# 226 rows in place of 256 in the last pair of row tiles of each attention head

**Trace summary.** The page is one execution under the profiler, slowest core; times in us unless marked ns, Lnnn a source line. Parts: engine busy times, 40 slices in busy tenths (PEclk is TensorE's granted clock), DMA queues, the critical chain, the costliest instruction groups (busy, mean ns, idle before and its releaser), DMA issues.

```text
span 1856.7 us, 30729 instructions
## 1 busy us (share of the span) xinstructions
PE 1745.5 (94%) x11805; PEld 1500.2 (81%) x11805; DVE 1245.1 (67%) x2366; ACT 908.2 (49%) x1468; POOL 432.3 (23%) x545
## 2 busy tenths in 40 slices
PE   4766999999999999999999999999999999999998
PEld 4665778888887888888888888887888888879777
DVE  7898865675856567668665665677557657675844
ACT  9996454454542445445433554455335446453221
POOL 3233130010381301001743010005621001036201
PEclk9998999999999999999999999999999999999899
DMA  3041552242310324224201332332114224241121
GB/s 126 2 130 69 209 160 89 95 129 89 114 39 22 105 76 142 95 75 132 67 23 59 108 125 81 106 116 75 35 30 131 87 82 146 85 139 43 42 89 64
DMA packets 63885, 168.62 MB, mean 91 GB/s; under 512 B 5957, under 2 KB 24250, under 8 KB 63735
## 3 DMA queue, kind: packets, MB, share of 16 engines
q10 hardware_dynamic: 23040, 102.41, 16.9%
q1 hardware_dynamic: 40700, 64.25, 10.8%
HBM read 145.04 MB, written 16.99 MB: 87 GB/s over the span
## 4 chain that ended last, share of the span: by engine, by line
PE 79%; DVE 10%; issue 4%; ACT 2%; DMA 1%; POOL 1%; DVEq 1%; SPq 0%; ACTq 0%; POOLq 0%
PE ps L1494 68%; PE ps L1716 9%; PE ps L1635 2%; DVE onehot L1055 1%; DVE prob L1248 1%; DVE CW L1088 1%; DVE PT_lo L1264 1%; DVE CW L1090 1%; DVE CW L1094 1%; POOL x L657 1%; DVE CW L1086 1%; ACT PT_hi L865 1%; DMA piece<-in_L_gnn_m_w_dram 1%; PE ps L1933 1%; DVEq L1078 0%
## 5 line engine op out<-in xcount | busy, mean ns | idle before, releaser
L865 ACT ACTIVATE PT_hi<-ps 128x512 fp32r<-128x512 f32 x400 | 238.4, 596 | 246.3 <-PE ps L1716 246.1
L1264 DVE TENSOR_TENSOR PT_lo<-ps,PT_hi 128x512 fp32r<-128x512 f32 x400 | 274.4, 687 | 49.8 <-ACT PT_hi L865 42.3
L847 ACT ACTIVATE prob<-prob,nmax 128x1250 f32<-128x1250 f32 x160 | 214.2, 1339 | 136.8 <-DVE nmax L1248 136.8
L1716 PE MATMUL ps<-ident,prob 128*128 128x128 f32 x1600 | 248.2, 278 | 12.2 <-DVE PT_lo L1264 12.0
L1248 DVE CUSTOM_DVE_ANT_0 prob<-ps,Lr 128x1250 f32<-128x1250 f32 x160 | 232.4, 1452 | 31.9 <-PE ps L1494 30.6
L1716 PEld LDWEIGHTS ps<-ident,prob 128*128 128x128 f32 x1600 | 181.9, 140 | 78.7 <-DVE PT_lo L1264 61.5
L1494 PE MATMUL ps<-PT_hi,v_hi 128*128 128x256 f32 x800 | 228.2, 285 | 1.2 <-DVE PT_lo L1264 1.2
L1494 PE MATMUL ps<-PT_lo,v_hi 128*128 128x256 f32 x800 | 226.1, 283 | 0.0
L1494 PE MATMUL ps<-PT_hi,v_lo 128*128 128x256 f32 x800 | 225.6, 282 | 0.0
L1494 PE MATMUL ps<-yT,wqk_hi 128*128 128x512 f32 (+1 forms) x768 | 213.0, 364 | 0.0
L1494 PE MATMUL ps<-k_hi,q_hi 128*128 128x512 f32 (+2 forms) x480 | 191.8, 400 | 0.5
(11 more groups left out here) (210 smaller groups left out, 3790.9 us busy)
## 6 DMA issues: line engine op xcount, KB each, us to landing
Lr<-l_table ACTq DMA_DIRECT2D x160, 625.0 KB, 3.9
piece<-in_L_gnn_m_w_dram SPq DMA_DIRECT2D x32, 256.0 KB, 2.7
w_table<-CW SPq DMA_DIRECT2D x5, 1250.0 KB, 8.2
prob<-w_table SPq DMA_DIRECT2D x10, 625.0 KB, 4.0
x<-in_x_dram SPq DMA_DIRECT2D x2, 2304.0 KB
CW<-CW SPq DMA_DIRECT2D x7, 625.0 KB
piece<-in_L_gnn_wo_dram SPq DMA_DIRECT2D x16, 256.0 KB, 4.8
piece<-in_L_gnn_wq_dram SPq DMA_DIRECT2D x15, 256.0 KB, 2.8
```

The costliest lines, as they stand in the source:

```text
L847: act.activation(buf, buf, ACT.Exp, bias=nmax[:, i % 4:i % 4 + 1], scale=-1.0, accum_out=prob[:, i % 3, N:N + 1]).then_inc(S["exped"], 1)
L865: act.activation(o, i, ACT.Copy).then_inc(S["pt_hi"], 1)
L1264: dve.tensor_tensor(lo, i, hi.bitcast(F32), ALU.subtract).then_inc(S["pt_split"], 1)
L1716: m = pe.transpose(bank(5 + n % 2, at * P, (at + 1) * P), prob[:, (NT * h + 2 * g + j) % 3, d * P:(d + 1) * P], ident[:])
```

**Old kernel.**

| what | value |
|---|---|
| time, median of 3 (lowest, highest) | 1860.27 us (1858.53, 1863.58) |
| the profiled execution's own time, and its span | 1858.52 us, 1856.7 us |
| TensorE matmul busy | 1745.5 us, 94% |
| VectorE busy | 1245.1 us, 67% |
| ScalarE busy | 908.2 us, 49% |
| chain that ended last, TensorE's share | 79% |
| matmuls of PT_hi and PT_lo with v | 2400, mean 282 to 285 ns |
| transposes of prob | 1600, mean 278 ns |
| mean granted TensorE clock | 0.991 |

**Computes.**

```python
N, D = x.shape                                # 1250, 512; NUM_HEADS = 4, Dh = 128
q = (x @ wq + bq).reshape(N, H, Dh) * Dh ** (-0.5)
k = (x @ wk + bk).reshape(N, H, Dh)
v = (x @ wv + bv).reshape(N, H, Dh)
scores = jnp.einsum('ehd,ehd->eh', q[src], k[dst])
ex = jnp.exp(scores - smax[src])
attn = ex / denom[src]
out = jax.ops.segment_sum(attn[:, :, None] * v[dst], src, num_segments=N)
x = x + out.reshape(N, D) @ wo + bo
```

**Change tried.** In the last pair of each head, the transposes of the second tile in rounds 3 and 4 take 98 rows of probabilities, so their results have 98 columns; the product with the values streams 226 columns and not 256; the two halves of its eviction, the projection of the second tile and the addition to x take as many columns or rows. Round 2, which mixes both tiles, stays as it was.

```diff
+        def pair(g):
+            return PAIR if g < GROUPS - 1 else P + LAST
...
             b = bank(5 + n % 2)
+            if r > 2 and n // 5 % GROUPS == GROUPS - 1:
+                j, d = ROUNDS[r][0]
+                return PT[:, d:d + 4, j * P:j * P + LAST], b.rearrange("p (d c) -> p d c", d=4)[:, :, 0:LAST]
...
-                    act.activation(oT_hi[:], bank(7, 0, PAIR), ACT.Copy).then_inc(S["o_hi"], 1)
+                    act.activation(oT_hi[:, 0:pair(g)], bank(7, 0, pair(g)), ACT.Copy).then_inc(S["o_hi"], 1)
...
-                    dve.tensor_tensor(oT_lo[:], bank(7, 0, PAIR), oT_hi[:].bitcast(F32), ALU.subtract).then_inc(S["o_split"], 1)
+                    dve.tensor_tensor(oT_lo[:, 0:pair(g)], bank(7, 0, pair(g)), oT_hi[:, 0:pair(g)].bitcast(F32), ALU.subtract).then_inc(S["o_split"], 1)
...
-                    dve.scalar_tensor_tensor(out=x[:, t, :], in0=bank(wo_bank(h, t)), scalar=rnorm[:, i % 8:i % 8 + 1], in1=x[:, t, :],
+                    n = P if t < NT - 1 else LAST
+                    dve.scalar_tensor_tensor(out=x[0:n, t, :], in0=bank(wo_bank(h, t))[0:n, :], scalar=rnorm[0:n, i % 8:i % 8 + 1], in1=x[0:n, t, :],
...
+                    rows = LAST if r > 2 and g == GROUPS - 1 else P
                     for at, (j, d) in enumerate(ROUNDS[r]):
-                        m = pe.transpose(bank(5 + n % 2, at * P, (at + 1) * P), prob[:, (NT * h + 2 * g + j) % 3, d * P:(d + 1) * P],
-                                         ident[:])
+                        m = pe.transpose(bank(5 + n % 2, at * P, at * P + rows), prob[0:rows, (NT * h + 2 * g + j) % 3, d * P:(d + 1) * P],
+                                         ident[0:rows, 0:rows])
...
-                        m = mm3(bank(7, 0, PAIR), v_hi[:, d, h * DH:(h + 1) * DH], v_lo[:, d, h * DH:(h + 1) * DH], PT_hi[:, d, :], PT_lo[:, d, :],
+                        m = mm3(bank(7, 0, pair(g)), v_hi[:, d, h * DH:(h + 1) * DH], v_lo[:, d, h * DH:(h + 1) * DH],
+                                PT_hi[:, d, 0:pair(g)], PT_lo[:, d, 0:pair(g)],
...
-                    cols = slice(j * P, (j + 1) * P)
-                    mm3(bank(b), oT_hi[:, cols], oT_lo[:, cols], wo_hi[:], wo_lo[:], True, True).then_inc(S["wo_ready"], 1)
+                    cols = slice(j * P, min((j + 1) * P, pair(g)))
+                    mm3(bank(b)[0:cols.stop - cols.start, :], oT_hi[:, cols], oT_lo[:, cols], wo_hi[:], wo_lo[:], True, True).then_inc(S["wo_ready"], 1)
```

**Effect.** Change in run time: -0.17%.

| | before | after |
|---|---|---|
| time, median of 22 runs each (lowest, highest) | 1860.05 us (1857.82, 1863.58) | 1857.11 us (1854.44, 1859.90) |
| ratio of after to before, 95% interval | | 0.9983 (0.9977 to 0.9990) |
| span of the profiled execution | 1856.7 us | 1856.5 us |
| start of the first masking (VectorE) | 230.68 us | 232.81 us |
| start of the last relu of the last layer's MLP less that | | 3.31 us shorter than before |

A forecast was written before the change was run, and what follows sets the result against it. TensorE, busy 94% of the span, leads with waits on other engines; last heads 0.5, transposes up to 1.2 and oT_lo 0.4 us make at most 2.1, counted as 1.9: 1858.4 us, range 1854.0 to 1862.5.

The forecast's parts named there:

- the product's saving: Last pair of each head, products of probabilities and values: 4.3 us of TensorE work goes, most of it off the path.
- the transposes: Rounds 3 and 4: 128 transposes, each 30 columns shorter, between TensorE-bound projections, save up to 1.2 us at 0.009 each.
- oT_lo: On VectorE, ahead of the new head's second masking: about 30 ns shorter twelve times, 0.4 us.
- The transposes of the last heads: Last head of each layer: counted among all 128 transposes between TensorE-bound projections, within the up to 1.2 us.
- the product's second half: Last head of each layer, where TensorE waits 1.62 us for y: only this half may count, 0.5 us in sum.
- slower transposes: Transposes with 98 rows on the partitions, at twice an estimated 0.09 us: 128 add 11.5 us, 1871.8 us.

**Why the prediction was right in direction and short in size.**

The prediction was 1.9 us less, 1858.4 us; 2.9 us less were measured, 1857.11 us, inside its range of 1854.0 to 1862.5. That range is three times as wide as the effect, so the hit alone says little, and the terms of the sum are judged one by one. The main argument, that most of the product's saving is off the path, held. One term, the transposes, was sized too small and counted at a place where it was worth nothing, and one term was missing.

**The main cause of the measured outcome.** The shorter transposes make the next head start earlier: put alone into the kernel before, they took 1.51 us off the twelve changes of head (each from the old head's last masking on VectorE to the new head's first), where the whole change takes 1.49. The rest is shorter evictions: oT_lo, the low part of a head's output, 0.4 us, and PT_hi and PT_lo, the two parts of the transposed probabilities, 0.9 us at the layers' ends (from ScalarE's split of an MLP weight to the first relu, 9.82 to 9.60 us, four times, with these alone). The last 0.35 us came with the rest of the change, 0.09 us in each layer's end; that the second half of the product gave them is read from the trace, where its 15 matmuls take 1.75 us there against 1.87, and was not run alone. Together that is 3.2 us of the 3.3 by which the stretch from the first masking to the last MLP is shorter in the trace; what is left is within the spread of the rest, since the time from a layer's last masking to that split, which waits for a DMA, goes from 8.29 to 8.78 us between layers of one trace.

**Right: the product's saving is nearly all off the path.** Sixteen products of 30 matmuls became 8 ns a matmul shorter, 3.8 us of TensorE work (4.3 had been forecast). With everything changed but the transposes and their evictions, the twelve changes of head stayed at 292.91 us against 292.79. Leaving out a further 6.6 us of matmuls from the first halves, on top of the change, moved the idle time ahead of the scores from 2.1 to 8.8 us and the ratio to the kernel before not at all (0.9983 both times). Leaving as much out of the second halves left the time from the new head's first masking to its second at 42.48 us against 42.49, for all twelve.

**Right: oT_lo.** 0.4 us was forecast from 30 ns twelve times; the time from the new head's first masking to its second, which ends behind oT_lo, fell by 0.42 us with the change and by 0.38 with the transposes put back.

**The transposes were mis-sized.** The step was to price 30 columns of a transpose at the 9 ns of 30 columns of a product, and to take something off that in case the weight loads set the distance. A round of four took 0.355 us before and 0.283 after, 18 ns for each transpose. The weight loads took 140 ns before and 141 with 98 rows, and the distance fell all the same, so that time did not set it. At 18 ns the 96 transposes between heads come to 1.7 us, near the 1.5 measured; the prediction had allowed at most 1.2 us for all 128.

**The transposes of the last heads were worth nothing.** The step was to let all 128 stand between TensorE-bound projections. The 32 in the last heads of layers do not: with the transposes alone a layer's end stayed at 9.82 us. In the first layer they are done before 497.3 us, and ScalarE, which evicts them, has the split of the MLP weight ahead of the last round's eviction and waits 1.78 us for its DMA, until 498.39.

**Missing: PT_hi and PT_lo at the end of a layer.** The prediction saw TensorE wait 1.62 us there for y, the normalised rows that the MLP takes, and counted only the product's second half behind that wait. It did not ask what makes y late. In ScalarE's list the split of an MLP weight waits for its DMA; behind it stand PT_hi of the last round of transposes, then on VectorE PT_lo of that round, the addition to x and the two steps that make y. Each of the two evictions is 0.10 to 0.12 us shorter with 392 columns than with 512 (0.48 against 0.58 us, 0.57 against 0.69), and with these evictions alone put in the stretch fell from 9.82 to 9.60 us in every layer.

**Did not come: slower transposes.** The forecast's way to a slower kernel, transposes with 98 rows on the partitions at twice the cost, is refuted: four of them hold TensorE for 0.28 us, and four with 128 rows for 0.36.

**What to carry to other kernels.**

Trimming an operand to its real size pays where the trimmed instruction stands in front of the engine that leads at that moment, and that changes within a few microseconds: here the largest cut, in the matmuls of the engine that is busy 94% of the time, gave a tenth of itself (0.35 of 3.8 us), and smaller ones in transposes and evictions gave the rest. So ask of each wait what made its releaser late, and follow that one step further, across the lists of the other engines. For effects of a tenth of a per cent, compare stretches between two events of the same work in two traces: where no landing of a DMA lies between them, they agreed to a few hundredths of a microsecond, while whole times of eleven runs could not tell 1.5 us from none.

**What the runs showed of the hardware that was not expected.**

30 columns did not cost the same in two kinds of matmul, both at a granted clock of 1.00 (290 to 312 us in both traces), the level of 2.4 GHz. Between 226 and 256 columns a product's distance from the next went from 0.111 to 0.119 us, 8 ns. Between 98 and 128 columns a transpose's went from 0.084 to 0.109 us, 25 ns, close to the ratio of 98 to 128. The transposes lost rows of the stationary operand too, so the columns alone are not shown to be the cause. The Trainium skill (TensorE: Matmul & The Clock Gate, Wait — 56ns, not 53.3ns?) states for back-to-back matmuls a distance of columns over 2.4 GHz plus about 2.5 ns; as an estimate from it, 30 columns would be worth 12.5 ns in either case. Neither measurement agrees, and the measured ones decide.

The same code met different clocks in different executions. At 88 to 95 us the granted clock was 0.76 before and 0.50, all at the lower level of 1.2 GHz, after; the kernels that ran it at 0.50 or 0.51 had their first masking at 232.81 to 232.99 us, and those at 0.76 at 229.82 to 230.68. That is 2.1 to 3.2 us, as much as the whole change, and it hides or doubles such a gain when two single executions are compared. The Trainium skill (the same page, What's actually happening) states that the point at which the clock rises differs between runs of one kernel; these traces, one of each kernel and all of the same code up to there, agree, with those numbers.
